# First expert layer: the multiplication by the combine weight moved from GpSimd to VectorE

**Profiler page.** The page is one execution under the profiler, slowest core; times in us unless marked ns, Lnnn a source line. Parts: engine busy times, 40 slices in busy tenths (PEclk is TensorE's granted clock), DMA queues, the critical chain, the costliest instruction groups (busy, mean ns, idle before and its releaser), DMA issues. The chain is left out here.

```text
span 2811.4 us, 38601 instructions
## 1 busy us (share of the span) xinstructions
PE 2545.4 (91%) x11485; PEld 1904.8 (68%) x11485; DVE 2455.2 (87%) x4300; ACT 1410.4 (50%) x1842; POOL 1523.1 (54%) x943
## 2 busy tenths in 40 slices
PE   3999999999999999659994799999999999999997
PEld 2666766767676777646663677777777777777775
DVE  7888888888888888968779899999999999999986
ACT  3222222223222232137774676676666667766765
POOL 1888688687868775438775113333333333333335
PEclk8999999999999999669997899999999999999998
DMA  6777677677767763125552787777677767777742
GB/s 231 263 264 266 245 266 264 247 266 255 265 249 265 256 248 106 35 66 150 138 148 80 282 333 246 263 252 255 247 261 251 254 251 253 256 258 257 260 173 60
DMA packets 203020, 631.52 MB, mean 225 GB/s; under 512 B 14737, under 2 KB 118241, under 8 KB 137313
## 3 DMA queue, kind: packets, MB, share of 16 engines
q1 hardware_dynamic: 198722, 627.96, 63.6%
q10 hardware_dynamic: 4128, 1.61, 0.3%
HBM read 620.56 MB, written 8.95 MB: 224 GB/s over the span
## 5 line engine op out<-in xcount | busy, mean ns | idle before, releaser
L1359 POOL TENSOR_TENSOR h<-h,cb 128x512 f32<-128x512 f32 x256 | 430.1, 1681 | 812.8 <-ACT h L1307 622.2
L516 POOL TENSOR_TENSOR accP<-accP,prod 128x512 f32<-128x512 f32 x450 | 765.7, 1702 | 133.7 <-DVE e_rows L540 84.3
L1370 DVE TENSOR_TENSOR lo<-raw,hi 128x1024 fp32r<-128x1024 f32 x512 | 654.5, 1311 | 55.6 <-ACT hi L1301 47.4
L1301 ACT ACTIVATE hi<-raw 128x1024 fp32r<-128x1024 f32 x512 | 536.7, 1059 | 263.1 <-PE bank L1514 245.1
L467 ACT ACTIVATE hi<-raw 128x1024 fp32r<-128x1024 f32 x272 | 287.7, 1061 | 723.6 <-PE bank L613 709.5
L548 DVE TENSOR_TENSOR lo<-raw,hi 128x1024 fp32r<-128x1024 f32 x272 | 510.2, 1915 | 0.0
L540 DVE CUSTOM_DVE_ANT_0 prod<-bank,raw 128x512 f32<-128x512 f32 x544 | 343.8, 687 | 157.6 <-POOL accP L516 89.7
L619 PE MATMUL bank<-raw,g 128*128 128x512 f32 x960 | 433.7, 594 | 0.0
L1512 PE MATMUL bank<-hi,gH 128*128 128x512 f32 x1024 | 401.7, 392 | 11.5 <-DVE lo L1370 11.4
L1514 PE MATMUL bank<-hi,gL 128*128 128x512 f32 x1024 | 399.8, 390 | 0.0
L1513 PE MATMUL bank<-lo,gH 128*128 128x512 f32 x1024 | 399.7, 390 | 0.0
(11 more groups left out here) (210 smaller groups left out, 3784.0 us busy)
## 6 DMA issues: line engine op xcount, KB each, us to landing
raw<-adj_tiles SPq DMA_DIRECT2D x512, 1024.0 KB, 4.8
cb<-c_dram SPq DMA_DIRECT2D x256, 256.0 KB, 5.3
bt<-x SPq DMA_DIRECT2D x16, 256.0 KB, 2.8
xb_dram<-xn SPq DMA_DIRECT2D x16, 256.0 KB, 2.3
nb<-xb_dram SPq DMA_DIRECT2D x16, 256.0 KB, 5.2
out<-oT SPq DMA_DIRECT2D x16, 256.0 KB, 2.5
stage<-w ACTq DMA_DIRECT2D x2, 512.0 KB, 14.9
stage<-w SPq DMA_DIRECT2D x1, 1024.0 KB, 5.5
```

What stands on the lines that cost most here:

```text
L516: nc.gpsimd.tensor_tensor(acc, old, prod[:, u.n % 2, m * W:(m + 1) * W], ALU.add).then_inc(acc_step, 1)
L1301: nc.scalar.activation(hi3[:, (2 * t + h) % 4, :], raw3[:, t % RING3, h * HALF:(h + 1) * HALF], ACT.Copy).then_inc(hi3_done, 1)
L1359: nc.gpsimd.tensor_tensor(h1[:, s % 4, :], h1[:, s % 4, :], cb1[:, (s // 2) % 4, :], ALU.mult).then_inc(scaled3, 1)
L1370: nc.vector.tensor_tensor(lo3[:, slot, :], raw3[:, t % RING3, h * HALF:(h + 1) * HALF], hi3[:, slot, :].bitcast(F32), ALU.subtract).then_i ...
```

**Starting point.**

| | before |
|---|---|
| time, median of 3 runs (lowest to highest) | 2809.89 us (2808.26 to 2812.26) |
| the profiled execution: own time / span | 2813.18 us / 2811.4 us |
| busy over the whole span: PE, DVE, POOL, ACT | 91%, 87%, 54%, 50% |
| first to last start of the multiplication L982 | 1242.6 to 1477.7 us |
| window 1320 to 1380 us: PE, DVE, POOL, ACT busy | 54.72, 48.17, 47.55, 44.13 us of 60 |
| the same window: granted TensorE clock, DMA share | 1.00, 0.52 |

**Reference program.**

```python
# tokens: 8192 x 128, 8 experts, two chosen per row
logits = tokens @ router_w.T
rw, re = top_k(softmax(logits), 2);  rw = rw / sum(rw)
combine = zeros(N, 8);  combine[row, re] = rw
out = tokens
for e in range(8):
    h = gelu(tokens @ w1[e] + b1[e])          # 128 -> 128
    out = out + combine[:, e:e+1] * (h @ w2[e] + b2[e])
```

**Change tried.** The `gpsimd` block of the first expert layer goes. VectorE issues the same multiplication, with the same waits: those of the first two experts ahead of the loop, and from then on the one of expert e + 2 right behind the subtraction of expert e. The eight initial counts of the semaphore `scaled` are now given by VectorE.

```diff
--- before.py
+++ after.py
@@ -972,19 +972,15 @@
                 act.wait_ge(stage_in, 32)
                 nc.scalar.activation(w2H1[:], W1RAW, ACT.Copy).then_inc(stageH_done, 1)
 
-            @block.gpsimd
-            def _(pool):
-                pool.sem_inc(scaled, 8)
-                with pool.Fori(0, PANELS) as p:
-                    for e in range(E):
-                        pool.wait_ge(gelu_done, p * E + (e + 5))
-                        pool.wait_ge(cb_in[e], p * 16 + 16)
-                        nc.gpsimd.tensor_tensor(h0[:, e, :], h0[:, e, :], cb0[:, e, :], ALU.mult
-                                                ).then_inc(scaled, 1)
-
             @block.vector
             def _(v):
+                def scale(p, e):
+                    v.wait_ge(gelu_done, p * E + (e + 5))
+                    v.wait_ge(cb_in[e], p * 16 + 16)
+                    nc.vector.tensor_tensor(h0[:, e, :], h0[:, e, :], cb0[:, e, :], ALU.mult).then_inc(scaled, 1)
+
                 v.sem_inc(hL_done, 8)
+                v.sem_inc(scaled, 8)
                 v.wait_ge(stageH_done, 1)
                 nc.vector.tensor_tensor(w1L1[:], W1RAW, w1H1[:].bitcast(F32), ALU.subtract).then_inc(stageL_done, 1)
 
@@ -1002,21 +998,27 @@
                                                  xn[:, bass.ds(p * BPP + b, 1), :].rearrange("p b d -> p (b d)"))
                     ins.then_inc(stats3_done, 1)
 
-                def panel(p, odd, first=False):
+                def panel(p, odd, first=False, last=False):
                     for e in range(E):
                         v.wait_ge(hH_done, p * E + (e + 1))
                         nc.vector.tensor_tensor(hL0[:, e % 2, :], h0[:, e, :], hH0[:, e % 2, :].bitcast(F32),
                                                 ALU.subtract).then_inc(hL_done, 1)
+                        if e + 2 < E:
+                            scale(p, e + 2)
+                        elif not last:
+                            scale(p + 1, e + 2 - E)
                         if e == 5 and not first:
                             rows2(p - 1, 1 - odd, p)
                         if e == 6 and not first:
                             stats_rows2(p - 1, p)
 
+                scale(0, 0)
+                scale(0, 1)
                 panel(0, 0, first=True)
                 with v.Fori(0, PANELS // 2 - 1) as g:
                     panel(g * 2 + 1, 1)
                     panel(g * 2 + 2, 0)
-                panel(PANELS - 1, 1)
+                panel(PANELS - 1, 1, last=True)
                 rows2(PANELS - 1, 1, PANELS)
                 stats_rows2(PANELS - 1, PANELS)
                 v.wait_ge(stageH_done, 2)
```

**After the run.** New time over old: 0.9889, so faster.

| | before | after |
|---|---|---|
| time, median (lowest to highest) | 2809.16 us (2808.26 to 2812.26) | 2778.78 us (2776.32 to 2779.82) |
| ratio of after to before | | 0.9889, 95% interval 0.9872 to 0.9906 |
| the profiled execution: own time / span | 2813.18 / 2811.4 us | 2779.13 / 2777.3 us |
| from the first to the last subtraction of the layer | 1244.6 to 1482.0: 237.4 us | 1243.0 to 1449.8: 206.8 us |

The kernel is 30.4 us faster. The last line of the table has it all: between its first and last subtraction the layer is 30.6 us shorter. On VectorE a subtraction for the weights of the second expert layer stands ahead of the layer's own (1237.8 us before, 1236.6 us after) and another behind them (1486.6 and 1454.5 us).

What follows compares the result with a forecast made beforehand. The prediction took VectorE as the nearest limit, TensorE close behind: 16 panels x (14.8 - 13.3) = 24 us, less some 2 us for start and end, gave 22 us and 2788 us, with 2779 to 2803 us 8 times in 10.

Steps and rivals of the forecast that it cites:

- The cause: First expert layer: y mostly waits for VectorE's subtraction, slowed to 1229 ns by GpSimd's multiplication beside it; undisturbed about 0.69 us.
- A panel before, 14.8 us: Steady part of the first expert layer before the change: 96 experts, taken as 12 panels, in 178 us.
- A panel after, 13.3 us: Steady panel of the first expert layer after the change: 12.6 us of VectorE work plus 0.7 us for handovers.
- the nearest limit: VectorE in a changed panel: 11.0 us for 16 operations plus 1.6 us additions and statistics, 12.6 us; TensorE close behind.
- 0.7 us for handovers: Estimated addition per changed panel for handovers between three nearly full engines.
- TensorE's own work: Per panel of the first expert layer: 48 matmuls need 11.0 us, about 12 with the turns and the bias matmul.
- 2 us lost at the start and the end: First expert layer: some 2 us taken off the 24 us gain for start and end, leaving 22 us.
- the 43.5 us for which the weight loads of y waited: Steady part before the change: y waiting for the subtraction over 12 panels, taken as most of what TensorE does not fill.
- The way to a slower kernel that was named: VectorE: each subtraction behind a multiplication stalls 0.2 us; panel about 15.2 us, kernel 2816 us; slower by over 0.2%: chance 0.06.

**Why the gain came out larger than predicted.**

**The main cause.** GpSimd's multiplication held up VectorE, and the matmuls of y waited for VectorE's subtraction. With the multiplication on VectorE itself the subtraction took 689 ns instead of 1229 and the kernel 2778.78 us instead of 2809.16. With GpSimd's work kept but nobody waiting for it, the kernel stayed at 2807.78 us; with such work added beside the changed kernel, it took 2873.66 us. With no multiplication anywhere the kernel took 2769.13 us, 38.7 us less than with GpSimd's work that nobody waits for, and doing the multiplication on VectorE costs 9.7 us of that again. That leaves 29.0 of the 30.4 us; the other 1.4 us lie between 2809.16 and 2807.78 us, two kernels whose runs overlap (2808.26 to 2812.26 us and 2803.46 to 2813.0 us).

**The cause was predicted, and held.** The forecast said that y waits for a subtraction slowed by GpSimd, that a slow operation of VectorE on one column (the hold, 1239 ns) shows the same, and that undisturbed the subtraction and the multiplication take 0.69 us each. The changed kernel has them at 689 and 685 ns, and the hold at 152 ns. The Trainium skill, "SBUF — State Buffer", section "Who interferes with whom", states that a VectorE instruction with two inputs in SBUF and a GpSimd instruction that reads SBUF exclude each other for a whole instruction. The traces agree: in the kernel before, 98 subtractions began during a multiplication of GpSimd, and they ended 0.55 us after it (one of them 0.57), while the addition with an input in PSUM ran in 0.68 us beside it.

**The size was wrong.** The forecast was 2788 us, 22 us faster, with 2779 us as the low end of its range; the measured 2778.78 us lies just below it, 30.4 us faster. Three terms of the sum, all off in the same direction, make up the 8.4 us between the gains, to within 0.3 us:

- *A panel before, 14.8 us.* It was 15.03. The forecast took the 96 experts on record in a 178 us window for twelve panels. But one of the 96 had begun before the window, and a panel's experts aren't evenly spaced (their subtractions start 1.0 to 3.1 us apart), so 96 on record were not twelve panels' time. Cut at the same matmul in neighbouring panels, a panel reads 15.03 us: 16 times 0.23 is 3.7 us.
- *A panel after, 13.3 us.* It was 13.11, and 16 times 0.19 is 3.0 us. The forecast made VectorE the nearest limit, with 12.6 us from 16 operations at 0.69 us and the rest of its work, and added 0.7 us for handovers between the engines. VectorE's operations start 0.60 to 0.61 us apart, so it was busy for 11.47 of 13.11 us and not full. TensorE was, with 12.95 us. TensorE's own work had been put at 12 us; without any multiplication the panel still took 12.65, of which the two bias matmuls took 1.05 us and the four turns 0.36 us. So the wrong engine was called the limit, and it is luck that the 12.6 us put down for VectorE lie beside TensorE's 12.65. What came on top of it was 0.46 us and not 0.7.
- *2 us lost at the start and the end.* Nothing was lost there: from VectorE's subtraction for the second expert layer's weights to the first subtraction of h it took 6.4 us, against 6.8 before, and behind the last one 4.7 us against 4.6.

One reading was off without entering the sum. The forecast took the 43.5 us for which the weight loads of y waited in 178 us for time that TensorE lost. Weight loads overlap the matmuls of other experts; the matmuls of y themselves waited 15.2 us for the subtraction in that stretch:

```profile
L1044 PE MATMUL bank<-hH,w2H 128*128 128x512 f32 x96 | 44.1, 459 | 15.7 <-DVE hL L1008 15.2
```

**The way to a slower kernel that was named did not come about.** The forecast feared 0.2 us of stall for each multiplication ahead of a subtraction, and 15.2 us a panel from it (its own 13.3 us with 8 times 0.2 make 14.9). In the steady part VectorE had no idle time ahead of any of the 91 multiplications in 148 us. A slower kernel comes about in another way: with the multiplication one expert ahead instead of two the kernel took 2828.4 us. There too VectorE never stood idle ahead of a multiplication, but it waited for ScalarE's rounding ahead of the subtraction, the rounding waited for the multiplication, and each expert needed 2.00 us for this ring.

**What to carry to other kernels.**

Where an engine is slow at something it does fast elsewhere in the same kernel, look at what runs beside it: work on an idle engine can cost more than it frees if it holds up the one that is waited for, as here, where taking it back gained 30.4 us. Once the work is on the same engine, put it far enough ahead that no result is waited for around a ring. And take a period from the same event in two neighbouring rounds, and an engine's load from the distance between starts, not from recorded durations.

**What the runs showed of the hardware.**

- VectorE's 128x512 operation with two SBUF inputs does not merely slow down beside GpSimd: where GpSimd's was at work, it ended 0.54 to 0.59 us after the end of GpSimd's, wherever in it it had begun. With GpSimd's work put back beside the changed kernel this holds for 126 of the 154 that began during one of GpSimd's; the other 28 ran through in 0.67 to 0.68 us, and there it was GpSimd's that was held (next point). The kernel before shows that it depends on the kind of operation and not on its size, in its timeline around a GpSimd multiplication:

```profile
1299.26 1.53 POOL L982 TENSOR_TENSOR h<-h,cb 128x512 f32<-128x512 f32 x1 [0.17 <-ACT h L935]
...
1299.56 0.68 DVE L995 TENSOR_TENSOR xn<-bank,xn 128x512 f32 x1
1300.16 1.18 DVE L1008 TENSOR_TENSOR hL<-h,hH 128x512 fp32r<-128x512 f32 x1
1301.27 1.24 DVE L66 TENSOR_TENSOR scrap_v<-scrap_v 128x1 f32<-128x1 f32 x1
```

  The addition from PSUM takes its 0.68 us, the subtraction ends 0.55 us after GpSimd, and the hold, of one column, takes 1.24 us beside the next GpSimd operation, against 0.15 us without one.
- The blocking goes both ways. In the kernel before, GpSimd's multiplication took 1.26 to 1.30 us when it began beside an idle VectorE. 81 of its 128 began during a subtraction, and they ended 1.12 to 1.16 us after the end of that subtraction; the average in the steady part was 1509 ns. Beside a VectorE that was busy all the time it was 1761 ns, and 14 times there it was on record with some 2.9 us, with two undisturbed operations of VectorE inside:

```profile
1339.19 0.68 DVE L991 TENSOR_TENSOR h<-h,cb 128x512 f32<-128x512 f32 x1
1339.30 2.90 POOL L983 TENSOR_TENSOR raw<-w1H 128x512 f32<-128x512 f32 x1 [2.02 <-ACT h L936]
...
1339.79 0.68 DVE L1015 TENSOR_TENSOR hL<-h,hH 128x512 fp32r<-128x512 f32 x1
1340.39 0.68 DVE L991 TENSOR_TENSOR h<-h,cb 128x512 f32<-128x512 f32 x1
1340.99 1.75 DVE L1015 TENSOR_TENSOR hL<-h,hH 128x512 fp32r<-128x512 f32 x1
```

- ScalarE's rounding was not touched by either: 632 ns before, 633 ns in the changed kernel and 631 ns with GpSimd's work added to it.
